# Four edits around a saturated TensorE: ScalarE's table loads, GpSimd's order, a halved last epilogue, and an earlier W in a graph-attention layer

## The diff under test

Four places.

1. *Main part.* In piece 0 of every block but the first, behind the second P_hi, ScalarE runs a GELU on one constant into an unused tile. The Exp for `e_M` moves ahead of the main part. GpSimd's `scale_bias` of a block moves from behind the load of piece 7 to behind the load of piece 0 of the following block. TensorE's loop ends one turn earlier, and its last two blocks are written out.
2. *Last epilogue.* The last group's matmuls are ordered by halves, tiles 0 and 1 first; denominators, statistics, variance, power and bias are done per half. GpSimd adds x for the odd tiles. Tile 2 is stored from ScalarE's queue, the others from SP's. SP reads the flag before it waits for the stores.
3. *Start.* W comes in two halves, from SP's and ScalarE's queues, each ahead of x; r comes behind x. TensorE transposes the first x ahead of the product with r, and does four matmuls of zeros in place of three.
4. *R's columns.* VectorE transposes `Rc` in 32x32 blocks, in piece 3 of block 0; SP stores them in four DMAs. TensorE's transpose and ScalarE's copy go.

The core of the diff:

```diff
@@ SP
-            sp.dma_start(w_in[:], W.rearrange("(t p) k -> p t k", p=P)).then_inc(s_w, 16)
+            sp.dma_start(w_in[:, 0, :], W[0:P, :]).then_inc(s_w, 16)
...
-            sp.wait_ge(s_Rtc, 1)
+            sp.wait_ge(s_Rt, 1)
...
-                sp.wait_ge(s_st, 16 * RT * NB + 1)
             applies(sp, main)
+
+        def on_sync_stored(sp):
+            sp.wait_ge(s_st, 16 * RT * NB + 1)
             sp.drain().then_inc(s_done, 1)
@@ GpSimd
                         load(ah, r_, c // 2, c % 2)
+                        if scale_of is not None and c == 0:
+                            scale_bias(scale_of)
...
-                        if before and c == 7:
-                            scale_bias(t - 1)
...
+                for h in range(2):
+                    u = 2 * h + 1
+                    pool.wait_ge(s_g, RT * (NB + 1) + u + 1)
+                    nc.gpsimd.tensor_tensor(y[:, u, :], y[:, u, :], x_res[:, u, :], ALU.add).then_inc(s_lastp, 1)
+                    v = slice(2 * h, 2 * h + 2)
+                    pool.wait_ge(s_lastvar, h + 1)
+                    nc.gpsimd.tensor_tensor(rstd[:, v], var_e[:, v], consts[:, 0, v], ALU.pow).then_inc(s_lastrs, 1)
@@ ScalarE
+            act.dma_start(w_in[:, 1, :], W[P:2 * P, :]).then_inc(s_w, 16)
...
+            nc.scalar.activation(e_M[:], top[:], ACT.Exp, scale=-ALPHA).then_inc(s_eM, 1)
             act.wait_ge(s_wh, NP - 1)
             late_high_part(NC - 4)
             late_high_part(NC - 3)
-            act.wait_ge(s_Rt, 1)
-            nc.scalar.copy(Rt, ps_Rt).then_inc(s_Rtc, 1)
...
+                            if before and c == 0 and u == 1:
+                                if not second:
+                                    act.wait_ge(s_table, t - 1)
+                                nc.scalar.activation(spare[:], consts[:, 0, 0:1], ACT.Gelu).then_inc(s_table, 1)
@@ VectorE
+                if n == 3:
+                    dve.wait_ge(s_Rc, 1)
+                    nc.vector.transpose(Rt.rearrange("p (h n) -> p h n", n=32),
+                                        Rc[:].rearrange("p (h n) -> p h n", n=32)).then_inc(s_Rt, 1)
...
+                last_den(0)
+                dve.wait_ge(s_xr, 16 * RT)
+                last_moments(0)
+                last_den(1)
...
+                last_moments(1)
+                last_moments(2)
+                last_scales(0)
+                last_moments(3)
+                last_scales(1)
@@ TensorE
-            for _ in range(3):
+            for _ in range(4):
...
+            transpose_x(0)
             pe.wait_ge(s_r, 16)
...
-            pe.wait_ge(s_Rc, 1)
-            nc.tensor.transpose(ps_Rt, Rc[:], ident[:]).then_inc(s_Rt, 1)
...
+                with pe.Fori(0, NAH - 1) as ah:
                     for r_ in range(2):
+                        row_block(ah, r_)
+                row_block(NAH - 1, 0)
+                row_block(NAH - 1, 1, last=True)
```

More of the change, by code:

```diff
@@ L315, in scale_bias, with block_loads @@
                     nc.gpsimd.tensor_tensor(bias[:], n_mean[:], rstd[:], ALU.mult).then_inc(s_bias, 1)
-                def block_loads(ah, r_, first=0, before=True):
+                def block_loads(ah, r_, first=0, before=True, scale_of=None):
                     t = 2 * ah + r_
@@ L503, in main @@
                 nc.scalar.activation(size[:], size[:], ACT.Identity, accum_out=sizes[:]).then_inc(s_size, 1)
-                nc.scalar.activation(e_M[:], top[:], ACT.Exp, scale=-ALPHA).then_inc(s_size, 1)
                 with act.Fori(1, NAH - 1) as ah:
@@ L828, in piece, with last_group @@
                         last.then_inc(s_free, 1)
-                with pe.Fori(0, NAH) as ah:
-                    for r_ in range(2):
-                        pe.wait_ge(s_g, 8 * ah + (4 * r_ + 4))
-                        piece(ah, r_, 0, first=True)
-                        with pe.Fori(1, PC - 1) as c:
-                            piece(ah, r_, c)
-                        pe.wait_ge(s_lo0, NC)
-                        pe.wait_ge(s_vl, 2)
-                        piece(ah, r_, PC - 1, final=True)
+                def last_group(ah, r_):
+                    G = GB * NB - 1
+                    pe.wait_ge(s_hi, G + 1)
+                    for h in range(2):
+                        for par in range(2):
+                            k = NC - 2 + par
+                            for v in (2 * h, 2 * h + 1):
+                                nc.tensor.matmul(acc[r_][:, v, 0:HC], P_hi[:, (GP - 1) % 2, par, bass.ts(v, P)],
+                                                 WV_hi[:, k, :], start=False, stop=False)
+                                nc.tensor.matmul(acc[r_][:, v, 0:FOUT], P_hi[:, (GP - 1) % 2, par, bass.ts(v, P)],
+                                                 WV_lo[:, k, :], start=False, stop=False)
+                        if h == 0:
+                            pe.wait_ge(s_lo, G + 1)
+                        for par in range(2):
+                            k = NC - 2 + par
+                            for v in (2 * h, 2 * h + 1):
+                                last = nc.tensor.matmul(acc[r_][:, v, 0:HC], P_lo[:, (GP - 1) % 2, par, bass.ts(v, P)],
+                                                        WV_hi[:, k, :], start=False, stop=(par == 1))
+                        last.then_inc(s_half, 1)
@@ new lines, in row_block @@
+                def row_block(ah, r_, last=False):
+                    pe.wait_ge(s_g, 8 * ah + (4 * r_ + 4))
+                    piece(ah, r_, 0, first=True)
+                    with pe.Fori(1, PC - 1) as c:
+                        piece(ah, r_, c)
+                    pe.wait_ge(s_lo0, NC)
+                    pe.wait_ge(s_vl, 2)
+                    if last:
+                        piece(ah, r_, PC - 1, groups=GP - 1)
+                        last_group(ah, r_)
+                    else:
+                        piece(ah, r_, PC - 1, final=True)
```

119 lines of the change are left out of this document (69 added, 50 removed).

## The program it belongs to

```python
Wh = X @ W.T
s_i = Wh @ r[:256, 0]
s_j = Wh @ r[256:, 0]
e = s_i[:, None] + s_j[None, :]
e = where(e >= 0, e, 0.2 * e)
e = where(A == 0, -inf, e)
out = gelu(softmax(e, axis=1) @ Wh)
return layernorm(X + out)
```

## The kernel as it stood

| what | us |
|---|---|
| median of three runs | 1563.2 |
| the profiled execution | 1564.42 |
| its span, first to last instruction | 1562.7 |
| TensorE busy in the span | 1542.8 |
| VectorE, ScalarE, GpSimd busy | 1484.2, 1211.6, 460.8 |
| start to the first matmul of the main part | 77.6 |
| main part | 1472.0 |
| last matmul to the end | 13.1 |

### Its profile

One profiled execution on the slowest core, in us unless ns is written; L12 is line 12 of the kernel. 1 busy time (PEld: TensorE's weight loads), 2 busy tenths in 40 slices (PEclk: granted clock), 3 DMA queues, 4 the chain that ended last, 5 costly groups with the idle time before them and its releaser, 6 DMA issues.

```text
span 1562.7 us, 37408 instructions
## 1 busy us (share of the span) xinstructions
PE 1542.8 (99%) x12839; PEld 1538.1 (98%) x12839; DVE 1484.2 (95%) x1857; ACT 1211.6 (78%) x1609; POOL 460.8 (29%) x667
## 2 busy tenths in 40 slices
PE   9999999999999999999999999999999999999996
PEld 8999999999999999999999999999999999999996
DVE  5899999999999999999999999999999999999996
ACT  6878888877787777787787777878778777777774
POOL 1112223333323333322333332233332233323222
PEclk9999999999999999999999999999999999999998
DMA  9746778769588686858877776877778687787861
GB/s 201 131 62 89 107 94 117 106 81 133 73 119 118 101 111 90 121 75 126 115 106 101 101 115 80 128 104 103 109 102 117 83 128 96 99 121 93 115 88 42
DMA packets 295102, 163.99 MB, mean 105 GB/s; under 512 B 12320, under 2 KB 291104, under 8 KB 295072
## 3 DMA queue, kind: packets, MB, share of 16 engines
q0 software_dynamic: 278976, 142.12, 69.5%
q1 hardware_dynamic: 15472, 21.28, 5.1%
q10 hardware_dynamic: 624, 0.26, 0.1%
HBM read 289.41 MB, written 8.42 MB: 191 GB/s over the span
## 4 chain that ended last, share of the span: by engine, by line
PE 95%; issue 3%; ACT 1%; POOL 1%; DMA 0%; DVE 0%; POOLq 0%; ACTq 0%; DVEq 0%; SPq 0%
PE acc L815 30%; PE acc L825 30%; PE acc L818 30%; PE acc L722 1%; PE acc L736 1%; PE acc L747 1%; PE acc L742 1%; ACT P_hi L477 0%; DMA w_in<-in_L_gnn_W 0%; ACT gates L381 0%; POOL fits L339 0%; POOL adj_in L273 0%; POOL fits L341 0%; PE acc L781 0%; PE acc L754 0%
## 5 line engine op out<-in xcount | busy, mean ns | idle before, releaser
L815 PE MATMUL acc<-WV_hi,P_hi 128*128 (+1 forms) x4096 | 998.4, 282 | 4.1 <-ACT P_hi L477 3.6
L818 PE MATMUL acc<-WV_lo,P_hi 128*128 (+1 forms) x4096 | 996.8, 281 | 0.0
L815 PEld LDWEIGHTS acc<-WV_hi,P_hi 128*128 128x128 f32 x4096 | 773.7, 189 | 6.2 <-ACT P_hi L477 4.1
L818 PEld LDWEIGHTS acc<-WV_lo,P_hi 128*128 128x128 f32 x4096 | 771.7, 188 | 0.0
L477 ACT CAST P_hi<-Pw 128x1024 fp32r<-128x1024 f32 x512 | 535.9, 1047 | 287.9 <-DVE Pw L613 152.5
L613 DVE SCALAR_TENSOR_TENSOR Pw<-R_row,X,gatesT 128x512 f32<-128x512 f32 x1024 | 710.8, 747 | 0.5 <-issue 0.5
L623 DVE TENSOR_TENSOR P_lo<-Pw,P_hi 128x1024 fp32r<-128x1024 f32 x512 | 625.5, 1222 | 40.2 <-ACT P_hi L477 35.9
L273 POOL DMA_DIRECT2D adj_in<-in_adj x512 | 330.4, 654 | 886.2 <-ACT gates L381 856.6
L825 PE MATMUL acc<-WV_hi,P_lo 128*128 (+1 forms) x4096 | 575.4, 283 | 0.0
L381 ACT ACTIVATE gates<-adj_in 128x1024 uint8<-128x1024 bf16 x512 | 536.8, 1048 | 29.1 <-DMA adj_in<-in_adj 28.9
L825 PEld LDWEIGHTS acc<-WV_hi,P_lo 128*128 128x128 f32 x4096 | 526.6, 189 | 0.0
(11 more groups left out here) (102 smaller groups left out, 345.0 us busy)
## 6 DMA issues: line engine op xcount, KB each, us to landing
adj_in<-in_adj POOLq DMA_DIRECT2D x512, 256.0 KB, 5.4
out<-y SPq DMA_DIRECT2D x64, 128.0 KB, 6.1
y<-in_x POOLq DMA_DIRECT2D x60, 128.0 KB, 5.9
Pw<-in_x SPq DMA_DIRECT2D x46, 128.0 KB, 5.5
R_row<-w_rows SPq DMA_DIRECT2D x15, 256.0 KB, 6.7
x_res<-in_x SPq DMA_DIRECT2D x20, 128.0 KB, 5.2
w_in<-in_L_gnn_W SPq DMA_DIRECT2D x1, 256.0 KB, 4.4
Pw<-in_x ACTq DMA_DIRECT2D x2, 128.0 KB, 4.1
```

The costliest lines, as they stand in the source:

```text
L815: nc.tensor.matmul(acc[r_][:, v, 0:HC], P_hi[:, u % 2, par, bass.ts(v, P)], WV_hi[:, k, :], start=(first and u == 0 and par == 0), stop=False)
L818: nc.tensor.matmul(acc[r_][:, v, 0:FOUT], P_hi[:, u % 2, par, bass.ts(v, P)], WV_lo[:, k, :], start=False, stop=False)
```

## On the chip

Run time went down by 0.64%.

The changed kernel takes 1554.42 us (four runs, 1552.15 to 1554.85) where the kernel before takes 1563.7 (four runs): ratio 0.9936, 95% interval 0.9922 to 0.995, so 7.8 to 12.2 us faster. 1554.0 was forecast. The profiled execution took 1554.82 us, its span is 1553.1 (before 1562.7).

The account below looks back on a forecast made before the run. TensorE bounds the kernel, with only 4.8 us of the main part not its own work. Start 0.1, R's columns -1.2, main part -5.1 and end -3.2 sum to -9.4: 1553.8, stated as 1554.0 us, range 1550.5 to 1558.5.

Parts of the forecast that it names:

- Table loads: Main part: removing ScalarE's table loads gains 2.5 us at blocks' first GELUs and 1.3 at one wait; added GELUs cost nothing.
- The price read from two groups of one block: Main part, block 4: a table load before the first GELU makes TensorE lose 0.35 us, counted seven times.
- GpSimd's order: Main part, block 3: issuing the load before the scale steps removes TensorE's wait at 344.61, worth 1.4 us.
- Rival C: Main part: GpSimd's scale steps end too late, ScalarE stands at piece 7 of 15 blocks; slower, 1570 us; chance 0.03.
- R's columns: Start of main part: transposing on VectorE lets P_hi start earlier; 1.2 us gained, bounds 0.3 and 1.8.
- The next waits: Ahead of the main part: ScalarE's copy of late products is next late; at upper clock VectorE's weights bound it.
- The start: Lead-in: x landing taken at 6.4 us makes the first product 0.1 us late.
- the 9.2 to 10.2 that were named as a sign of being right: Lead-in: the first product comes within 9.2 to 10.2 us if the forecast is right.
- the 6.9 that the prediction put for this rule alone: Lead-in: if extra queues save only issue time, x lands at 6.9 us and the first product is 0.6 late.
- The end: Last epilogue: by halves, with stores on two queues and an early flag read, gains 3.2 us; bounds 1.0 and 4.2.
- the long landing of 3.1: Last epilogue: the last stores land at D+8.9, or at D+10.0 with a landing of 3.1 us.
- The flag's 0.8 us: Program end: SP reads the flag while stores fly, saving 0.8 of the 1.4 us behind the last landing; bounds 0 and 1.4.

Follow-up runs that it names:

- tables_only: The kernel before with only the table-load change (one-element GELU per row block, e_M's Exp ahead of the main part); 1558.93 us, ratio 0.9975.
- before_again: The kernel before, unchanged, profiled once more; 1563.85 us (one run).
- pool_only: The kernel before with only GpSimd's order changed (a block's scale and bias after the next block's first load); 1562.73 us, ratio 1.0003.
- start_undone: The changed kernel with its old start put back (W in one transfer, r ahead of x, three warm-up matmuls); 1553.78 us, ratio 0.9945.
- tail_only: The kernel before with only the new last epilogue, and TensorE's last two blocks written out; 1560.03 us, ratio 0.9981.
- after: The changed kernel itself, as first measured; 1554.42 us, ratio 0.9936.
- after_again: The changed kernel, unchanged, run once more; 1554.39 us, ratio 0.9946.
- combined: The changed kernel with early votes and flag, an own last-epilogue buffer, GpSimd's second add and VectorE's second denominators moved earlier; 1555.31 us, ratio 0.9947.

## Looking back

### Why the prediction was right, and where it was not

**The total.** -9.4 was forecast, 9.3 came (1563.7 to 1554.4). But the sum has a term of 1.4 that is not there, and the four runs of before in this result lie high: beside the medians of its later runs, 1562.73 to 1563.12, the changed kernel is 8.3 to 8.7 faster. So the total fits better than its terms do, and by that much the hit is luck.

**Table loads: right.** 3.8 forecast, 4.0 measured (tables_only against before_again); nothing was paid for the added GELUs (196 ns each). The price read from two groups of one block, 0.35, held for six of the seven; one cost 0.45.

**GpSimd's order: wrong.** "With the load first, the data is there 4.5 us earlier, more than the 3.67" holds: counted from TensorE's wait near 262 us, the load is issued after 64.4 us in pool_only and after 69.9 in before_again, 5.5 earlier. But the 1.4 us taken for it are not there: the wait it was to cure appears in one of four executions with the old order. The step that failed is taking a single wait in one profiled execution for a cost of the code; with it the main part was put at 5.1, and 4.0 came. Rival C's danger, a late scale step, did not come either: the step ends 7.1 us behind the squares, as reckoned (pool_only, 325.42 to 332.49), though the power got slower (2407 ns on the mean, 1422 before).

**R's columns: right in mechanism, its size hangs on the clock.** 1.2 forecast (bounds 0.3 and 1.8) at the granted clock of 0.78 of the earlier trace rows; measured 0.1 to 0.3, 1.2 to 1.6 or 1.5 to 1.8 as the clock falls. The next waits were named rightly: P_hi for VectorE's weights at full clock, and for ScalarE's copy of the late products at the lower one (start_undone, where P_hi follows that copy at 74.92).

**The start: no gain, as forecast, but r was missed.** 0.1 late was forecast. The first product is at 9.12 to 10.70 us in the seven executions with the new start (10.0 on the mean, four of them outside the 9.2 to 10.2 that were named as a sign of being right), and at 9.24 to 9.64 in the six with the old one (9.5). The time shows nothing of it: start_undone's is that of the changed kernel. x came when it was reckoned to, at 5.91 to 6.78 (6.4 was taken). The step that failed is r, whose move behind W and x the prediction did not cost: TensorE waits 0.29 to 1.50 us for it. The Trainium skill ("DMA: Bandwidth & Descriptors", section "Issuing engines are not separate DMA queues") says that another queue saves only issue time. For r, which lands after 7 us from either of two queues, the traces agree; x came 0.1 to 1.0 us sooner than the 6.9 that the prediction put for this rule alone.

**The end: right, by two errors that cancel.** 3.2 forecast; 3.0 in tail_only, 2.4 to 3.0 in the others. The last scaled tile came some 0.7 us earlier than reckoned (GpSimd's add took 0.72 instead of 1.0 us, its powers 0.83 and 0.71 instead of 1.04), but the last landing took 3.2 to 3.8 where 2.0 was taken; the long landing of 3.1 that the earlier trace rows shows was put into the range alone. The new wait of the first GELU for the stores of the block ahead was missed (0.33 us). The flag's 0.8 us came: behind the last landing 0.5 us are left, against 1.3 before.

**Together.** The parts, 4.0, 3.0 and, at a clock near 0.8, 1.4, make 8.4, which is what the changed kernel gains on the later runs of before (8.3 to 8.7); the rest of the 9.3 is within the intervals.

### What to carry to other kernels

A wait that stands once in one profiled execution is not yet a cost of the code; look at a second execution before an edit is priced by it, above all where a DMA ends the wait. A term read from a pattern that repeats, as the late group at the first GELU of a block, came out here to 0.1 us a time. Where the granted clock of a stretch differs between two traces, compare that stretch only with executions at the same clock.

### What was not expected of the hardware

The same code has the first product for the scores at 68.33 and at 66.04 us, and the stretch behind it at 1.00 and at 0.64 of the clock, in two executions (after, after_again). TensorE's granted clock over 8 to 12 us was 0.57 in the one and 1.00 in the other:

```profile
8.00:12.00 4.00, 4.00 (x23) 4.00 (x24) 1.35 (x3) 0.75 (x2) 0.00 (x0) 0.57 1.03 235
```

```profile
8.00:12.00 4.00, 4.00 (x35) 3.94 (x36) 2.01 (x5) 1.94 (x7) 0.00 (x0) 1.00 1.05 255
```

What GpSimd reads beside VectorE can cost VectorE more than its own work: the bias of two columns took 0.69 us beside GpSimd's add and 0.16 alone (L727). The Trainium skill ("SBUF — State Buffer", section "Who interferes with whom") says that a VectorE instruction with two inputs from SBUF contends with a GpSimd instruction that reads there. For the bias the trace agrees; VectorE's add at 1544.72, which begins ahead of GpSimd's power at 1544.89, keeps its 0.42 us. In combined a `tensor_scalar` with one tile from SBUF took 0.59 beside the add against 0.17; whether for the same reason, no run here shows.
